# Float32 products as three products of high and low parts in a transformer block's feed-forward, with block-diagonal weighted sums

### What does this kernel compute?

```python
def layer0(x):                      # LayerNorm, conv + block-causal attention + routed LoRA feed-forward
    ...
def layer1(x):                      # 4 x 512 tokens of 512 floats
    xn = layernorm(x)
    q, k, v, = (linear(xn, w, b).reshape(B, S, 32, 16) for w, b in ...)
    scores = einsum('bshd,bstd->bsht', q, k) / 4      # per token: 32 heads against 32 heads
    probs = softmax(scores)
    context = einsum('bsht,bstd->bshd', probs, v).reshape(B, S, 512)
    gate, up = split(xn @ dequant(w_gu), 2)           # 512 -> 2 * 1376, 4-bit weights
    h = silu(gate) * up
    return x + context + h @ dequant(w_d)             # 1376 -> 512
```

### What was edited?

- q's and k's parts are all written to DRAM before the first load of q back.
- The gate and up products of tiles 3 to 10 and the down products 5 to 9 are computed from high and low parts of type float32r: for each float32 product three (high x high, high x low, low x high). ScalarE makes the high parts by copying, GpSimd the low parts by subtracting. Operands `gu_lo` and `d_lo` overlie `gu` and `d`. A tile's gate and up take 24 matmuls of 256 columns, a split down product 6 matmuls of 512.
- The weighted sums put the values of four tokens on the diagonal of a 128x64 block that is zero elsewhere (GpSimd's memsets, 4 ScalarE copies a chunk, at tiles 0 and 1); 32 matmuls a chunk (128x64 by 32) take the place of 128. The result is copied by ScalarE from PSUM and turned by 8 transposes a chunk on TensorE before VectorE's transpose as before.
- For this the tokens of the turned activations are reordered within a chunk, and the gating writes them back in order.

```diff
...
+def by_place(ap):
+    return ap.rearrange("p (c q g) -> p c q g", q=TPG, g=NG)
+def by_token(ap):
+    return ap.rearrange("p (c g q) -> p c q g", q=TPG, g=NG)
 def carrier_of(nc, ctx, name):
...
 SBUF_FIRST = 16512
...
     third = 4 * KD * D
+    N_HI, SPLIT = 3, 3
+    D_SPLIT = range(5, FT - 1)
     yf, vT = at.row(at.w1, (("yf", [P, NCH, D], F32), ("vT", [P, NCH, D], F32)))
...
     th, gs, h = at.row(at.w1 + 2 * third, (("th", [P, 2, L], F32), ("gs", [P, 2, L], F32), ("h", [P, NH, L], F32)))
-    T, ct, qk3 = at.row(at.stage, (("T", [P, NCH, NG * H1], F32), ("ct", [P, NCH, DH1, H1], F32), ("qk3", [P, NQK, 3, L], BF16)))
+    T, ct, qk3, osb = at.row(at.stage, (("T", [P, NCH, NG * H1], F32), ("ct", [P, NCH, DH1, H1], F32), ("qk3", [P, NQK, 3, L], BF16), ("osb", [P, NCH, OA, OB, H1], F32)))
+    vb, mx, sm, rs = at.row(at.stage + KEYS_AT + 6 * GU_COLS, (
+        ("vb", [P, NCH, NG, TPG, DH1], F32), ("mx1", [P, NCH, NG], F32), ("sm1", [P, NCH, NG], F32), ("rs1", [P, NCH, NG], F32)))
+    gu_hi = at("gu_hi", [P, N_HI, KD, 2 * P], F32R, at.stage + 12288)
+    x_hi = at("x_hi", [P, KD, L], F32R, at.stage + 36864)
+    d_hi, h_hi = at.row(at.stage + 57344, (("d_hi", [P, len(D_SPLIT), D], F32R), ("h_hi", [P, NH, L], F32R)))
+    d_lo, h_lo = keep["d_lo"], at("h_lo", [P, NH, L], F32R, at.w1 + 2 * third + 4 * 4 * L)
+    x_lo = at("x_lo", [P, KD, L], F32R, at.w1)
     xT, xn, qb, kb = at.row(at.stage + 32768, (("xT1", [P, KD, L], F32), ("xn1", [P, NT, D], F32), ("qb", [KS, H1, L], BF16), ("kb", [KS, H1, L], BF16)))
...
     bvb = at("bvb", [P, D], F32, at.stage + STAGE - 4 * D)
-    mx, sm, rs = at.row(at.stage + 32768 + 4096, (("mx1", [P, NCH, NG], F32), ("sm1", [P, NCH, NG], F32), ("rs1", [P, NCH, NG], F32)))
-    veps = keep["veps1"]
-    rstd = keep["rstd1"]
+    gu_lo = keep["gu_lo"]
     MM, ACC, SC, OUT = 0, 2, 4, 6
...
-    M_SCORES, M_WEIGHTED = (4, 5), (7, 8)
+    M_SCORES, M_WEIGHTED, M_TURNED = (4, 5), (7, 8), (8, 9)
     LATE = (KD - 1,)
...
     def projected_in(c, k):
-        return xT[:, k:k + 2, c * P:(c + 1) * P]
+        return xT[:, k:k + 2, c * P:(c + 1) * P].rearrange("p k (q g) -> p k q g", q=TPG)
     def turned_in(c, k):
-        return ps[:, XT[c][k // 2], 0:2 * P].rearrange("p (k t) -> p k t", k=2)
+        return ps[:, XT[c][k // 2], 0:2 * P].rearrange("p (k g q) -> p k q g", k=2, g=NG)
...
             sp.dma_start(qk_dram[u // NQ, u % NQ].rearrange("w p t -> p w t"), qk3[:, u, :, :]).then_inc(qk_out[u // NQ], 16)
-            if u % NQ == NQ - 1:
-
-                n, dst, parts = ((0, qb, QPARTS), (1, kb, KPARTS))[u // NQ]
-                sp.wait_ge(qk_out[n], 16 * NQ)
-                for place, part in enumerate(parts):
-                    src = bass.AP(qk_dram.tensor, (n * NQ * 3 + part) * P * L, [[HPT * L, DH1], [3 * P * L, NQ], [1, HPT * L]])
-                    own = dst[place:KS:len(parts), :, :].rearrange("p (u h) t -> p u (h t)", h=HPT)
-                    sp.dma_start(own, src).then_inc(qk_in, 16)
+        for n, dst, parts in ((0, qb, QPARTS), (1, kb, KPARTS)):
+            sp.wait_ge(qk_out[n], 16 * NQ)
+            for place, part in enumerate(parts):
+                src = bass.AP(qk_dram.tensor, (n * NQ * 3 + part) * P * L, [[HPT * L, DH1], [3 * P * L, NQ], [1, HPT * L]])
+                own = dst[place:KS:len(parts), :, :].rearrange("p (u h) t -> p u (h t)", h=HPT)
+                sp.dma_start(own, src).then_inc(qk_in, 16)
...
+        def down_low(n):
+            i = n - D_SPLIT.start
+            pool.wait_ge(s_["h_hi_made"], i + 1)
+            pool.tensor_tensor(h_lo[:, n % NH, :], h[:, n % NH, :], h_hi[:, n % NH, :].bitcast(F32), ALU.subtract).then_inc(s_["h_lo_made"], 1)
+            pool.wait_ge(s_["d_hi_made"], i + 1)
+            pool.tensor_tensor(d_lo[:, n, 0:D], d[:, n, 0:D], d_hi[:, i, :].bitcast(F32), ALU.subtract).then_inc(s_["d_lo_made"], 1)
+        def x_low():
+            pool.wait_ge(s_["x_hi_made"], 1)
+            pool.wait_ge(s_["vT_ready"], NCH)
+            pool.tensor_tensor(x_lo[:], xT[:], x_hi[:].bitcast(F32), ALU.subtract).then_inc(s_["x_lo_made"], 1)
+        def gu_low(m):
+            pool.wait_ge(s_["gu_hi_made"], m - SPLIT + 1)
+            v = gu[:, :, 2 * m * P:2 * (m + 1) * P]
+            pool.tensor_tensor(gu_lo[:, :, 2 * m * P:2 * (m + 1) * P], v, gu_hi[:, (m - SPLIT) % N_HI, :, :].bitcast(F32), ALU.subtract).then_inc(s_["gu_lo_made"], 1)
         def normalise(c):
...
             gather(n)
+        for c in range(NCH):
+            pool.memset(vb[:, c].rearrange("p g q d -> p (g q d)"), 0.0).then_inc(s_["zeroed1"], 1)
         for u in range(NQK):
             last_qk(u)
-        for f, c in ((normalise, 0), (normalise, 1), (context, 0), (context, 1)):
-            f(c)
+        x_low()
+        for m in range(FT):
+            if m + SPLIT < FT:
+                gu_low(m + SPLIT)
+            if m - 1 in D_SPLIT:
+                down_low(m - 1)
+            if m - 1 in M_SCORES:
+                normalise(M_SCORES.index(m - 1))
+            if m - 1 in M_TURNED:
+                context(M_TURNED.index(m - 1))
...
             act.activation(v, v, ACT.Exp, scale=DH1 ** -0.5).then_inc(s_["exp_ready"], 1)
+        def down_high(n):
+            i = n - D_SPLIT.start
+            act.wait_ge(s_["h_ready"], n + 1)
+            act.wait_ge(s_["sc_full1"], NCH)
+            act.activation(h_hi[:, n % NH, :], h[:, n % NH, :], ACT.Copy).then_inc(s_["h_hi_made"], 1)
+            act.wait_ge(s_["d_made"], n + 1)
+            act.activation(d_hi[:, i, :], d[:, n, 0:D], ACT.Copy).then_inc(s_["d_hi_made"], 1)
+        def x_high():
+            act.activation(x_hi[:], xT[:], ACT.Copy).then_inc(s_["x_hi_made"], 1)
+        def gu_high(m):
+            if m < SPLIT + N_HI:
+                act.wait_ge(keep["gu_made"], 2 * KD)
+                act.wait_ge(qk_out[0], 16 * NQ)
+                act.wait_ge(qk_out[1], 16 * NQ)
+            else:
+                act.wait_ge(s_["gu_full"], m - N_HI + 1)
+            act.activation(gu_hi[:, (m - SPLIT) % N_HI, :, :], gu[:, :, 2 * m * P:2 * (m + 1) * P], ACT.Copy).then_inc(s_["gu_hi_made"], 1)
+        def place(c):
+            act.wait_ge(s_["vT_ready"], c + 1)
+            act.wait_ge(s_["zeroed1"], c + 1)
+            for q in range(TPG):
+                r = slice(32 * q, 32 * q + 32)
+                last = act.activation(vb[r, c, :, q, :], vT[r, c, :].rearrange("p (d g) -> p g d", g=NG), ACT.Copy)
+            last.then_inc(s_["v_placed"], 1)
+        def o_copy(c):
+            act.wait_ge(s_["av_done1"], c + 1)
+            half = slice(0, TPG * DH1)
+            for hf in range(2):
+                act.activation(osb[half, c, :, 2 * hf:2 * hf + 2, :].rearrange("p a b h -> p b a h"),
+                               ps[half, OUT + hf, :].rearrange("p (b a h) -> p b a h", b=2, h=H1), ACT.Copy).then_inc(s_["o_ready1"], 1)
...
             qk_mid(u)
-        at = {M_SCORES[0]: (exps, 0), M_SCORES[1]: (exps, 1)}
+        act.wait_ge(s_["xT_act1"], NCH * KD // 2)
+        act.wait_ge(s_["xt_done1"], 2 * NCH)
+        x_high()
+        at = {0: (place, 0), 1: (place, 1), M_SCORES[0]: (exps, 0), M_SCORES[1]: (exps, 1), M_WEIGHTED[0]: (o_copy, 0), M_WEIGHTED[1]: (o_copy, 1)}
         for m in range(FT):
             gate_tanh(m)
+            if m + SPLIT < FT:
+                gu_high(m + SPLIT)
+            if m - 1 in D_SPLIT:
+                down_high(m - 1)
             if m in at:
...
-            dve.wait_ge(s_["av_done1"], c + 1)
-            dve.transpose(ct[:, c, :, :].rearrange("p d h -> p (d h)"), ps[:, OUT + c, :]).then_inc(s_["ct_ready"], 1)
+            dve.wait_ge(s_["otr_full"], c + 1)
+            dve.transpose(ct[:, c, :, :].rearrange("p d h -> p (d h)"), ps[:, SC + c, :].rearrange("p (n d) -> p d n", d=DH1)).then_inc(s_["ct_ready"], 1)
...
                 dve.wait_ge(s_["down_done"], m - NH + 1)
-            dve.tensor_tensor(h[:, m % NH, :], gs[:, b, :], ps[:, MM + b, L:2 * L], ALU.mult).then_inc(s_["h_ready"], 1)
+            dve.tensor_tensor(by_token(h[:, m % NH, :]), by_place(gs[:, b, :]), by_place(ps[:, MM + b, L:2 * L]), ALU.mult).then_inc(s_["h_ready"], 1)
...
             pe.wait_ge(s_["T_ready"], c + 1)
-            pe.wait_ge(s_["vT_ready"], NCH)
+            pe.wait_ge(s_["v_placed"], c + 1)
+            if c > 0:
+                pe.wait_ge(s_["o_ready1"], 2 * c)
             for g in range(NG):
-                for q in range(TPG):
-                    own = slice(32 * q, 32 * q + 32)
-                    last = pe.matmul(ps[own, OUT + c, :].rearrange("p (d g) -> p g d", g=NG)[:, g, :], T[own, c, g * H1:(g + 1) * H1],
-                                     vT[own, c, :].rearrange("p (d g) -> p g d", g=NG)[:, g, :], start=True, stop=True, skip_group_check=True)
+                last = pe.matmul(ps[0:TPG * DH1, OUT + g // HB, (g % HB) * H1:(g % HB + 1) * H1], vb[:, c, g, :, :].rearrange("p q d -> p (q d)"),
```

(45 more changed lines are left out.)

### What does the profiler show before the change?

The page is one execution under the profiler, slowest core; times in us unless marked ns, Lnnn a source line. Parts: engine busy times, 40 slices in busy tenths (PEclk is TensorE's granted clock), DMA queues, the critical chain, the costliest instruction groups (busy, mean ns, idle before and its releaser), DMA issues.

```text
span 191.0 us, 3615 instructions; the slowest of 8 cores (186.5 to 191.0 us)
## 1 busy us (share of the span) xinstructions
PE 168.7 (88%) x1499; PEld 122.9 (64%) x1499; DVE 97.8 (51%) x194; ACT 47.0 (25%) x149; POOL 49.6 (26%) x51
## 2 busy tenths in 40 slices
PE   0199999999999999769999999979999969689993
PEld 0175678786766576449688688766777746557740
DVE  1744639336883969647826447815095720401312
ACT  2010650646654364230055301000203000000000
POOL 0592000000342789647414500000030400020300
PEclk9999999999999999999999999996999965969999
DMA  6999999999998017533803696750000000000002
GB/s 106 225 269 292 297 322 336 332 331 317 298 218 277 37 24 150 117 114 79 168 34 104 161 212 183 184 148 3 0 3 0 3 3 0 3 3 3 0 0 110
DMA packets 10387, 26.13 MB, mean 137 GB/s; under 512 B 1618, under 2 KB 4946, under 8 KB 9604
## 3 DMA queue, kind: packets, MB, share of 16 engines
q1 hardware_dynamic: 8756, 18.70, 34.4%
q0 software_dynamic: 1296, 6.85, 13.1%
q10 hardware_dynamic: 320, 0.36, 1.2%
HBM read 23.81 MB, written 2.10 MB: 136 GB/s over the span
## 4 chain that ended last, share of the span: by engine, by line
PE 70%; DMA 10%; ACT 5%; SPq 4%; issue 4%; DVE 4%; POOL 1%; ACTq 0%; DVEq 0%
PE ps L1214 12%; PE ps L1205 11%; PE ps L694 10%; PE ps L1160 6%; DMA qk_dram<-qk 4%; PE ps L758 4%; DMA kb<-qk_dram 4%; SPq L944 3%; PE ps L1189 3%; DMA xin<-x 3%; PE ps L1179 3%; PE ps L796 3%; PE ps L773 2%; PE ps L808 2%; PE ps L1168 2%
## 5 line engine op out<-in xcount | busy, mean ns | idle before, releaser
L1205 PEld LDWEIGHTS ps<-xT,gu 128*128 128x128 f32 x176 | 34.6, 197 | 9.6 <-issue 5.2
L1205 PE MATMUL ps<-xT,gu 128*128 128x256 f32 x176 | 40.3, 386 | 0.0
L1214 PE MATMUL ps<-d,h 128*128 128x512 f32 x44 | 25.6, 724 | 0.0
L1089 DVE SCALAR_TENSOR_TENSOR gs<-th,ps 128x256 f32<-128x256 f32 x11 | 4.6, 421 | 38.8 <-ACT th L996 38.8
L341 POOL TENSOR_TENSOR prob<-prob,rsum 128x512 f32<-128x512 f32 x8 | 8.9, 1109 | 40.7 <-DVE rsum L583 40.7
L694 PE MATMUL ps<-xT,w_conv 128*128 128x256 f32 x72 | 19.2, 428 | 0.2 <-ACT xT L420 0.2
L996 ACT ACTIVATE th<-ps 128x256 f32<-128x256 f32 x11 | 4.3, 389 | 56.7 <-PE ps L1205 56.7
L694 PEld LDWEIGHTS ps<-xT,w_conv 128*128 128x128 f32 x72 | 15.0, 213 | 4.8 <-issue 2.2
L1160 PE MATMUL ps<-xT,w 128*128 128x128 f32 x128 | 15.1, 277 | 0.8 <-ACT xT L1000 0.6
L1160 PEld LDWEIGHTS ps<-xT,w 128*128 128x128 f32 x128 | 14.5, 192 | 1.4 <-issue 0.6
L1214 PEld LDWEIGHTS ps<-d,h 128*128 128x128 f32 x44 | 9.5, 226 | 8.7 <-issue 8.4
(11 more groups left out here) (127 smaller groups left out, 240.7 us busy)
## 6 DMA issues: line engine op xcount, KB each, us to landing
w<-w_in SPq DMA_DIRECT2D x3, 1024.0 KB, 14.1
w_rest<-w_rest_in SPq DMA_DIRECT2D x5, 512.0 KB, 21.4
w_conv<-w_conv_in SPq DMA_DIRECT2D x4, 576.0 KB, 14.0
qk_dram<-qk SPq DMA_DIRECT2D x8, 192.0 KB, 4.0
qb<-qk_dram SPq DMA_DIRECT2D x6, 256.0 KB, 5.4
kb<-qk_dram SPq DMA_DIRECT2D x6, 256.0 KB, 5.8
pk<-gu_packed_in SPq DMA_DIRECT2D x4, 352.0 KB, 15.0
w_rest<-w_rest_in SPq DMA_DIRECT2D x1, 1024.0 KB, 19.8
```

The source lines that it names most:

```text
L1205: last = pe.matmul(ps[:, MM + m % 2, up * L:(up + 1) * L], gu_tile(m, k, up), xT[:, k, :], start=(k == 0), stop=(k == KD - 1))
L1214: last = pe.matmul(ps[:, ACC + t, :], h[:, n % NH, t * P:(t + 1) * P], d[:, n, 0:D], start=(n == 0), stop=(n == FT - 1), skip_group_check= ...
```

### What were the times without the change?

| | |
|---|---|
| median of 3 runs | 194.44 us |
| the profiled execution's own time | 193.3 us |
| its span, slowest core (core 6) | 191.0 us |
| spans of the 8 cores | 186.5 to 191.0 us |
| TensorE busy | 168.7 us (88%) |
| VectorE busy | 97.8 us (51%) |
| GpSimd busy | 49.6 us (26%) |
| ScalarE busy | 47.0 us (25%) |
| mean granted TensorE clock, core 6 | 0.964 |

### What was expected?

TensorE was taken to bound the kernel; savings of 7.1 (gate/up), 2.2 (downs), 2.5 (weighted sums), 2 (clock) and 1 us (k's wait), less 2 for loads and waits, made 12.8 us: 181.6 us, range 176.5 to 187.5.

### What happened to the run time?

The edit saved 5.7% of the run time.

The kernel after takes 183.0 us (median; 182.5 to 183.8), before 194.4 us, ratio 0.943 (95% interval 0.940 to 0.945): 11.4 us faster by the medians, 5.7% by the ratio. Some executions of any of these kernels fall into a slower state with a lower granted clock, and the ratios leave them out. The profiled execution's span fell from 191.0 to 180.8 us.

A forecast was written before the change was run, and what follows sets the result against it.

The forecast's parts named there:

- the limit that TensorE sets: Whole kernel where the change acts: TensorE bounds it, idling little but for 1.2 us before k's parts land.
- the split passes: Gate/up and down products in float32r: eight tiles save 7.1 us, five down products 2.2 us.
- the clock: Behind the weighted sums: granted clock fell to half, some 4.6 us lost, 2 us expected back.
- one pass at half of float32's time, 107 ns for 256 columns: Split gate/up tiles: float32r at bfloat16-like half rate, 2.56 us a tile, 0.89 us less.
- the 2 us set aside for loads and waits: Whole sum: 2 us deducted for weight loads not quite hidden and for waits, 1 us of it for waits.
- The weighted sums: Weighted sums: 64 passes instead of 256, no gap, some 3 us a chunk, 0.7 us for transposes; 2.5 us saved.
- ScalarE and GpSimd fit into tiles of 4 us: Split tiles: ScalarE some 2.4 us, GpSimd 2.1 us for gate/up or 1.8 us for down; close at tile 6.
- 1 us from k's earlier arrival: Before the scores: with k's writes early, TensorE's wait shrinks by about 1 us.
- The other side: Split products: float32r at float32's pass rate adds 13.7 us in tiles, 4.3 us in downs; about 206 us; slower 0.05.
- The order of the writes: k's writes ahead of q's loads: the wait before the scores shrinks by about 1 us.

### Why was the prediction nearly right, and where its terms were off?

The forecast was 181.6 us in a range of 176.5 to 187.5; measured were 183.0. The direction, the one pass of a float32r product and the limit that TensorE sets were right. Of the terms, the two largest were off in opposite directions: the split passes gave 3 to 6 us less than forecast, and the clock gave 4 us more. That the sum came out within 1.4 us is luck.

**The main cause of the measured 11.4 us is that TensorE no longer stands still between its pieces, and so keeps its full clock.** This gave some 8 us, the split of the products the other 3. TensorE's timeline of the slowest core before shows the idle times in brackets and the slow pieces behind them:

```profile
128.31 2.52 PE L1179 MATMUL ps<-kb,qb 96*32 96x32 bf16 x128 [1.21 <-DMA kb<-qk_dram]
130.76 3.68 PE L1214 MATMUL ps<-d,h 128*128 128x512 f32 x4
...
154.72 1.25 PE L1189 MATMUL ps<-vT,T 32*32 32x16 f32 x76 [2.21 <-issue]
155.90 3.78 PE L1214 MATMUL ps<-d,h 128*128 128x512 f32 x4
159.48 4.64 PE L1205 MATMUL ps<-xT,gu 128*128 128x256 f32 x16
...
167.71 1.14 PE L1189 MATMUL ps<-vT,T 32*32 32x16 f32 x97 [2.14 <-issue]
168.78 3.46 PE L1214 MATMUL ps<-d,h 128*128 128x512 f32 x4
```

Half clock (granted 0.50 from 155.90 to 159.48 us: 1.2 GHz) cost 1.70 us in the down product behind the first scores (3.68 against 1.98 us), 1.80 us and 1.02 us in the down product and the gate/up tile behind the first weighted sums (3.78 and 4.64 against 1.98 and 3.62), and 1.48 us in the product behind the second: 6.0 us. After the change the granted clock is 1.00 through all of these pieces, that is 2.4 GHz. From that core to the slowest after, the stages of layer 1 add up as 6.0 us of clock, 0.8 in the sums, 1.3 in the stage before the scores without the split, and a net 3.3 of the split; a start of layer 1 later by 0.65 us and some 0.5 us of small things take 1.2 back, which leaves the 10.2 us by which the two spans differ.

With the block-diagonal sums and the early writes of k but no split product the kernel took 185.95 us, and the granted clock was 1.00 on all eight cores through the feed-forward; so some 8 of the 11.4 us need no float32r at all. What went with the fall is idle time: two gaps of 2.2 us in the sums and 1.2 us of waiting for k. With the writes of k put first in the old kernel and nothing else, the wait and the fall behind the scores went on all eight cores. With the old sums under the split products, the first chunk's 256 small passes ran without a gap over 0.4 us, and the clock stayed full behind them on all eight cores; over that kernel, the one before and the old one with the early writes alone, 38 of 40 gaps of 1.9 to 2.5 us in the sums had half clock behind them. Among full-size products a wait did it less surely: after 1.8 us, in the kernel after, on none of eight cores; after 2.6 us, with the block copies made two tiles later, on three of eight; after 6.2 to 8.0 us, with k's writes late again, on all eight. So idle time came before each of these falls, and what work stands around it matters too. The Trainium skill (TensorE: Matmul & The Clock Gate, "What's actually happening") says that the throttled state is the default and activity releases it. The traces agree: 1.00 behind gapless work and 0.50 behind most gaps in the sums.

**The clock was mis-sized.** The prediction put the loss at 4.6 us, all behind the sums, and expected 2 of it back. It was 6.0 us on the slowest core: 4.3 us behind the sums and 1.70 us behind the scores, which the forecast had not counted; and all of it came back.

**The passes were mis-sized.** The step "one pass at half of float32's time, 107 ns for 256 columns" missed by a ninth: float32r matmuls start 119 ns apart (119.71 to 122.33 us for 22 steps), so a tile takes 2.87 us, not 2.56, against 3.45 before. Eight tiles save 4.6 us instead of 7.1. A pass of 512 columns takes 233 ns instead of 213, and five down products save about 1.2 us instead of 2.2 (0.32 us each for the two behind the second sums and the transposes, 4.57 against 5.16 us for the three at the end, a wait of 0.2 us for a low part included). The split as a whole was forecast at 9.3 us, less some of the 2 us set aside for loads and waits. In the trace it is 5.2 us faster than the unsplit kernel behind the scores (51.2 against 56.4 us) and 1.9 us slower ahead of them, and the medians, 185.95 and 183.0 us, put its net at 3 us (by the two ratios, 3.5). No float32r product was in the trace before, so the half rate was an assumption from bfloat16's rows. What adds the ninth was not taken apart.

**The weighted sums.** "Some 3 us a chunk, less 0.7 us for the transposes, 2.5 us saved in all" came out as 3.85 us and 0.64 us a chunk, 9.0 us for both against 9.8 us with the gaps: 0.8 us saved. 64 passes take 60 ns each. The gaps, 4.35 us in all, went as forecast, but 3.5 us of longer bare work took most of that back; what their going was worth lies in the clock, 4.3 us. Why the stream of small matmuls has a gap is not shown by a run. In the traces a packet of an instruction queue moves within 0.7 us of the start of each of the 40 gaps, so a wait of TensorE for its instructions is the likeliest cause: the old form issues 128 matmuls in 2.5 us, the new one 32 in 3.8 us.

**The step that failed is "ScalarE and GpSimd fit into tiles of 4 us".** By their own busy time they did. But VectorE was slowed by GpSimd: while GpSimd subtracted, VectorE's sum of the down nibbles took 3.57 us instead of 1.63, and the scaling of a down tile 2.09 us instead of 0.68. With the eight subtractions left out (the output then lacks the low parts of the weights) both went back, and the kernel took 181.7 us. The Trainium skill (SBUF — State Buffer, "SBUF: two separate sides") calls the port pair of the two engines "an exclusive lock, not a bandwidth split", taken by VectorE's two-port modes and by its operations with two inputs in SBUF; the durations agree, and the held sum ended 1.48 us after the subtraction. ScalarE's four copies into the blocks took 1.1 us each and stood ahead of the tanh of tile 1. But in the kernel without the split the same copies cost nothing (the scores came 19.08 us after tile 0). Moving them two tiles later gave 183.5 us, no gain, as VectorE then met more of the subtractions and, on three cores, the clock fell behind the longer wait. With the copies gone altogether, in the kernel with the old sums, three scalings took 6.1 us instead of 1.9, TensorE waited 2.6 and 2.1 us, and the stage came out at 24.5 us. So between tile 0 and the first scores, where the forecast had 1.8 us from two split tiles and 1 us from k's earlier arrival, the stage took 20.97 us where it had taken 20.36.

**The other side**, float32r passes at float32's rate with some 206 us, did not come: 119 ns against 215 ns for 256 columns.

**The order of the writes** was taken for 1 us. Alone in the old kernel it gave 190.8 us, 3 us less, as the fall of the clock behind the scores went with the wait; put back under all the other changes it took 189.4 us, 6.4 us more, since the high parts lie over the buffer that k is written from and ScalarE stood 6.2 us for it.

### What carries over to other kernels?

A gap of 2 us in a stream of small matmuls mostly costs twice: once as idle time (4.35 us here) and once in the pieces behind it, at half clock (4.3 us). Price the second from the rows behind the gap, and look for it behind waits for DMA too, though among full-size products a wait of that length is followed by it less often. A form with fuller matmuls can win though its bare work is longer (4.5 against 2.5 us a chunk here), if it runs without a gap. When work is given to an idle GpSimd, price what VectorE does at that time, not GpSimd's own load. See also which buffers the new operands lie over: they turn a slack transfer into a condition. And when an experiment's time matches its expectation, compare the stages too: the kernel with the old sums came within 1.5 us of its forecast, with 3.6 us lost in a stage where 2 to 3 us were expected back.

### What did the runs show of the hardware?

- A float32r matmul is one recorded pass of 119 ns for 256 columns and 233 ns for 512, where float32 takes two of 215 and 430 ns. Three products of parts are thus 0.83 and 0.81 of the float32 product, measured pass against pass, not the 0.75 that half-length passes would give.
- A wait of TensorE for k of 1.2 to 2.5 us was followed by the half clock on four cores, one of 0.45 to 1.8 us by none on the other four: the same kernel has falls on some cores and not on others.
- A wait of TensorE for VectorE of 1.8 us among full-size products was followed by the half clock on none of eight cores, one of 2.6 us on three of eight (block copies later) and on one of eight (old sums; there a second wait of 2.1 us, 2 us later, was followed by it on five of the other seven), one of 6.2 to 8.0 us on all eight.
- In each of 40 gaps of 1.9 to 2.5 us in streams of 32x32 by 16 matmuls, a packet of the instruction queue moved within 0.7 us of the gap's start.
- A ScalarE copy of 32 partitions by 512 elements, strided on both sides, took 1.1 us, as long as its copy of 128 partitions by 1024 elements in runs of 256 (1.05 us).
- VectorE's single-input split of 128x704 words, 0.6 us alone, took 2.3 to 2.5 us beside a GpSimd subtraction.
